# Attention with a routed expert layer: the first norm's variance from squares on ScalarE, and the routing moved in between the pairs of tiles

### What does this kernel compute?

```python
x = x + attention(layernorm(x), ctx, Wq, bq, Wk, bk, Wv, bv)   # softmax over 64 keys
xf = layernorm(x).reshape(T, D)
gates = softmax(xf @ Wg.T); topw, topi = top_k(gates, 2)
e_ord = topi.T.reshape(-1)                     # first choices of all tokens, then second ones
oh = one_hot(e_ord, E)
cnt = (cumsum(oh, 0) - oh)[e_ord]              # place of the token in its expert
within = cnt < C                               # C = 1075
h = gelu(buf @ W1 + b1); y = h @ W2 + b2       # buf: rows by expert and place
x = x + sum over k of topw * within * y        # back at the token
```

### What does the change do?

The statistics instructions on the input are gone. The score matmul gets one more column that yields the negative mean, scaled; ScalarE copies it beside x, and two Square activations per pair, with that column as bias, sum the squared differences to the variance. So the variance of pair s-1 is made in step s, and everything behind it moves back a step: scores are read in s-2, attention is s-3, x1 s-4, and the second half's rows s-5. The scores have two PSUM banks in place of one; x has eight buffers in place of four, and its first eight pairs and the first expert's weights are loaded ahead. The routing of chunks 0 to 2 is done one chunk at a time in steps 9 to 20: choosing and placing in one step, slots and the first one-hot in the next, the second one-hot and the table groups in the two that follow. Only chunk 3 is left behind the steps. The casts of the first expert's weights move from steps 16 and 17 to steps 8 to 15, one each.

```diff
-    KG = KEYS + E
+    KG = KEYS + E + 1
+    XW = ROW + 1
+    XR = 8
+    STEPS = PAIRS + 5
...
-        x_sb = tmp("x_sb", [P, 4, 2, ROW])
+        x_sb = tmp("x_sb", [P, XR, 2, XW])
         xT = tmp("xT", [P, 2, KD, 2 * P])
-        stat1 = tmp("stat1", [P, 2, 2, 6])
-        mv1 = tmp("mv1", [P, 2, 2, 2])
+        squares = tmp("squares", [P, 2, 2, D], BF16)
+        ssq = tmp("ssq", [P, 2, 2])
...
+        def due(s, lag):
+
+            return 0 <= s - lag < PAIRS
+
+        def batch_due(s):
+
+            return s >= 6 and s % 2 == 0
+
+        def routing_due(s, lag):
+
+            chunk, rest = divmod(s - 9 - lag, CH // 2)
+            return chunk if rest == 0 and 0 <= chunk < CHUNKS - 1 else None
...
+            for pair in range(1, XR):
+                load_x(pair, pair)
+            load_w1(0)
+            load_w2(0)
+            load_b2(0, 0)
+            for pair in range(PAIRS):
+
+                sp.wait_ge(x1_made, pair + 1)
+                if pair + XR < PAIRS:
+                    load_x(pair + XR, pair % XR)
+                sp.dma_start(out_pairs[pair], x1[:, pair % 2, :, 0:D]).then_inc(x1_stored[pair % 2], 16)
...
+            pool.memset(a_sb[:, :, :, KG - 1:KG], -float(D) ** -1.5).then_inc(mean_col_made, 1)
...
+                    pool.wait_ge(ssq_made, p + 1)
+                    if p > 1:
+                        pool.wait_ge(scores_read, p - 1)
+                    pool.tensor_scalar(var1[:, r], ssq[:, r], 1.0, EPS, ALU.mult, ALU.add).then_inc(var1_made, 1)
...
+                if due(s, 0):
+                    act.wait_ge(xT_made, s + 1)
+                    if s > 1:
+                        act.wait_ge(scores_made, s - 1)
+                    act.copy(xT[:, s % 2], ps_xT[:].rearrange("p (k t) -> p k t", k=KD)).then_inc(xT_copied, 1)
+                if due(s, 1):
+
+                    p = s - 1
+                    act.wait_ge(xg_copied, p + 1)
+                    if p > 1:
+                        act.wait_ge(var1_made, p - 1)
+                    for t in range(2):
+                        ins = act.activation(squares[:, p % 2, t], x_sb[:, p % XR, t, 0:D], ACT.Square, scale=float(D) ** -0.5, bias=x_sb[:, p % XR, t, ROW:XW], accum_out=ssq[:, p % 2, t:t + 1])
+                    ins.then_inc(ssq_made, 1)
+                if due(s, 2):
+                    p = s - 2
+                    r = p % 2
+                    act.wait_ge(score_scaled, p + 1)
+                    if p > 1:
+                        act.wait_ge(pT_made, p - 1)
+                        act.wait_ge(pinv_made, p - 1)
                     for t in range(2):
                         ins = act.activation(prob[:, r, t], score[:, r, t], ACT.Exp, bias=nmax[:, r, t:t + 1], accum_out=psum_row[:, r, t:t + 1])
                     ins.then_inc(probs_made, 1)
+                if due(s, 5):
+
+                    p = s - 5
+                    act.wait_ge(shift2_made, p + 1)
+                    act.wait_ge(rows_stored[p % 4 // 2], 16 * (p // 4 + 1))
+                    act.activation(rows[:, p % 4, 1], x1[:, p % 2, 1], ACT.Identity, scale=rstd2[:, p % 2, 1:2], bias=shift2[:, p % 2, 1:2]).then_inc(rows1_made, 1)
+                if 4 <= s < 4 + TOP_K:
+                    act.wait_ge(routing_consts, 4)
+                    act.activation(iota_slot[:, s - 4], iota_odd[:], ACT.Copy, scale=(0.5 / P, -0.5 / P)[s - 4]).then_inc(iota_scaled, 1)
+                if batch_due(s):
+                    gate_exp(s // 2 - 2)
+                if routing_due(s, 0) is not None:
+                    copy_counts(routing_due(s, 0))
+                if routing_due(s, 2) is not None:
+                    token_rows(routing_due(s, 2))
+                if 8 <= s < 16:
+                    if s == 8:
                         act.wait_ge(w1_in, 16)
+                    if s == 12:
                         act.wait_ge(w2_in, 16)
+                    (w1_high, w2_high)[s // 4 - 2](0, 0, s % 4)
+                if batch_due(s):
+                    store_rows(s // 2 - 2)
+
+            for s in range(STEPS):
+                step1(s)
+            copy_counts(CHUNKS - 1)
+            token_rows(CHUNKS - 1)
...
-                    for t in range(2):
-                        ins = dve.bn_stats(stat1[:, r, t], x_sb[:, ring, t, 0:D])
-                    ins.then_inc(stats1_made, 1)
...
-                        ins = dve.bn_aggr(mv1[:, r, t], stat1[:, r, t])
...
+                if routing_due(s, 0) is not None:
+                    chunk = routing_due(s, 0)
+                    if chunk == 0:
+                        dve.wait_ge(routing_consts, 12)
+                        dve.wait_ge(iota_scaled, TOP_K)
+                    dve.wait_ge(gexp_made, 2 * chunk + 2)
+                    choose_first(chunk, chunk + 1)
+                    choose_second(chunk, chunk + 1)
+                    routed.append(n)
+                if routing_due(s, 1) is not None:
+                    chunk = routing_due(s, 1)
+                    slots(chunk, chunk + 1)
+                    one_hots(chunk, 0)
+                if routing_due(s, 2) is not None:
+                    one_hots(routing_due(s, 2), 1)
+                if batch_due(s):
...
+            choose_first(CHUNKS - 1, CHUNKS)
+            choose_second(CHUNKS - 1, CHUNKS)
             routed.append(n)
+            slots(CHUNKS - 1, CHUNKS)
             for k in range(TOP_K):
+                one_hots(CHUNKS - 1, k)
...
+                if routing_due(s, 2) is not None:
+                    add_to_table(routing_due(s, 2), 0)
+                if routing_due(s, 3) is not None:
+                    add_to_table(routing_due(s, 3), 1)
+                if routing_due(s, 0) is not None:
+                    place_tiles(routing_due(s, 0))
+                if s == 0:
+                    value_gates()
+                if 1 <= s <= B:
+                    values(s - 1)
+                if s == B + 1:
+                    pe.wait_ge(values_made, 2 * B)
+                    pe.matmul(ps_place[:], zeros_bf[:, 0:P], zeros_bf[:], start=True, stop=False, skip_group_check=True)
+                    pe.matmul(ps_table[:, 0:4 * NT], zeros_bf[:, 0:P], zeros_bf[:, 0:4 * NT], start=True, stop=False, skip_group_check=True)
+                if 4 <= s < PAIRS:
                     keep_warm(7)
...
+            def place_tiles(chunk):
+                pe.wait_ge(route, routed[chunk])
+                if chunk:
+                    pe.wait_ge(counts_copied, chunk)
+                count_tiles(chunk).then_inc(counts_made, 1)
+                rank_in_tile(chunk, chunk + 1)
+                pe.wait_ge(counts_copied, chunk + 1)
+                add_earlier(chunk).then_inc(place_made, 1)
+
+            pe.wait_ge(small_copied, 3)
+            for s in range(STEPS):
+                step1(s)
+            place_tiles(CHUNKS - 1)
             keep_warm(12)
-            pe.wait_ge(route, routed[1])
-            count_tiles(EARLY // CH).then_inc(counts_made, 1)
-            rank_in_tile(EARLY // CH, CHUNKS)
-            add_to_table(0, 1)
-            pe.wait_ge(counts_copied, 2)
-            add_earlier(EARLY // CH).then_inc(place_made, 1)
-            for chunk in range(1, TILES // CH):
-                for k in range(TOP_K):
-                    add_to_table(chunk, k)
-                    keep_warm(3)
+            for k in range(TOP_K):
+                add_to_table(CHUNKS - 1, k)
```

More of the change, by code:

```diff
@@ L98, in xattn_moe @@
         w2_raw = sb("w2_raw", [P, HC, D])
[L99 to L102, removed]
+        w1_hi, w1_lo = [sb("w1_hi0", [P, KD, H], F32R)], [sb("w1_lo0", [P, KD, H], F32R)]
+        w2_hi, w2_lo = [sb("w2_hi0", [P, HC, D], F32R)], [sb("w2_lo0", [P, HC, D], F32R)]
         b2_wide = sb("b2_wide", [P, 2, D])
@@ L324, in load_x @@
             def load_x(pair, ring):
-                sp.dma_start(x_sb[:, ring, :, 0:D], one(x_pairs, pair)).then_inc(x_in[ring], 16)
+                sp.dma_start(x_sb[:, ring, :, 0:D], x_pairs[pair]).then_inc(x_in[ring], 16)
             sp.dma_start(ctx_sb[:], ctx.rearrange("b k c -> (b k) c").rearrange("(n p) c -> p n c", p=P)).then_inc(ctx_in, 16)
@@ L445, in routing_constants, with step1 @@
                     pool.affine_select(out=later[:], in_=later[:], compare_op=ALU.is_gt, fill=0.0, base=0, pattern=[[CH * E, CHUNKS], [CH * E, TOP_K], [1, CH * E]], channel_multiplier=-1).then_inc(routing_consts, 1)
[L447 to L457, removed]
-                    pool.tensor_tensor(rstd1[:, r], var1[:, r], minus_half[:], ALU.pow).then_inc(rstd1_made, 1)
[L459 to L463, removed]
+            def step1(s):
+                if s < 9:
+                    routing_constants(s)
+                if due(s, 1):
[5 more added lines that the diff above has]
+                    pool.tensor_scalar(var1[:, r], ssq[:, r], 1.0, EPS, ALU.mult, ALU.add).then_inc(var1_made, 1)
+                    pool.wait_ge(var1_made, p + 1)
```

(180 more changed lines are left out.)

191 lines of the change are left out of this document (51 added, 140 removed).

### What does the profiler show before the change?

The page is one execution under the profiler, slowest core; times in us unless marked ns, Lnnn a source line. Parts: engine busy times, 40 slices in busy tenths (PEclk is TensorE's granted clock), DMA queues, the critical chain, the costliest instruction groups (busy, mean ns, idle before and its releaser), DMA issues. The chain is left out here.

```text
span 566.0 us, 11428 instructions
## 1 busy us (share of the span) xinstructions
PE 528.6 (93%) x3668; PEld 493.6 (87%) x3669; DVE 332.4 (59%) x948; ACT 236.9 (42%) x529; POOL 260.8 (46%) x308
## 2 busy tenths in 40 slices
PE   6997887999999999999999999999999999999970
PEld 3776765569999999999999999999999999999960
DVE  4588888864565465556645754665566456544420
ACT  1245655323354445344434543453444345443320
POOL 4378665016134545554454455445544545552332
PEclk9999998659999999999999999999999999999995
DMA  6436553105145234522452452245234523221212
GB/s 175 149 112 195 186 167 134 39 1 187 62 112 132 43 53 113 122 53 63 104 124 38 112 131 47 47 112 121 51 77 87 123 43 46 51 43 23 29 19 22
DMA packets 41804, 50.26 MB, mean 89 GB/s; under 512 B 6184, under 2 KB 37512, under 8 KB 41760
## 3 DMA queue, kind: packets, MB, share of 16 engines
q0 software_dynamic: 14944, 18.05, 19.0%
q1 hardware_dynamic: 22592, 27.38, 15.4%
q10 hardware_dynamic: 4224, 4.33, 2.4%
HBM read 32.14 MB, written 17.59 MB: 88 GB/s over the span
## 5 line engine op out<-in xcount | busy, mean ns | idle before, releaser
L526 POOL DMA_INDIRECT out_dram<-y_out,unit_token x72 | 119.3, 1658 | 201.3 <-DMA out_dram<-y_out,unit_token 90.2
L653 ACT ACTIVATE h_f<-bank,b1T 128x384 f32<-128x384 f32 (+1 forms) x192 | 106.8, 559 | 194.5 <-PE bank L1280 188.2
L1020 DVE CAST h_hi<-h_f 128x384 fp32r<-128x384 f32 (+1 forms) x192 | 71.5, 372 | 173.2 <-ACT h_f L653 172.0
L1297 PE MATMUL bank<-w_hi,h_hi 128*128 128x256 f32 (+1 forms) x576 | 164.7, 286 | 0.0
L1298 PE MATMUL bank<-w_lo,h_hi 128*128 128x256 f32 (+1 forms) x576 | 162.4, 282 | 0.0
L1299 PE MATMUL bank<-w_hi,h_lo 128*128 128x256 f32 (+1 forms) x576 | 162.1, 281 | 0.0
L1277 PE MATMUL bank<-in_hi,w_lo 128*128 128x384 f32 (+1 forms) x384 | 126.0, 328 | 0.0
L1280 PE MATMUL bank<-in_lo,w_hi 128*128 128x384 f32 (+1 forms) x384 | 125.5, 327 | 0.0
L1276 PE MATMUL bank<-in_hi,w_hi 128*128 128x384 f32 (+1 forms) x384 | 125.0, 326 | 0.1
L1298 PEld LDWEIGHTS bank<-w_lo,h_hi 128*128 128x128 f32 (+1 forms) x576 | 104.7, 182 | 0.7
L1297 PEld LDWEIGHTS bank<-w_hi,h_hi 128*128 128x128 f32 (+1 forms) x576 | 104.2, 181 | 0.5
(11 more groups left out here) (172 smaller groups left out, 547.3 us busy)
## 6 DMA issues: line engine op xcount, KB each, us to landing
w_raw<-in_L_ffn_W_dram SPq DMA_DIRECT2D x16, 1024.0 KB, 5.5
rows_scratch<-rows ACTq DMA_DIRECT2D x8, 528.0 KB, 3.3
x_sb<-in_x_dram SPq DMA_DIRECT2D x16, 256.0 KB, 3.1
out_dram<-x SPq DMA_DIRECT2D x16, 256.0 KB, 3.2
out_dram<-y_out,unit_token POOLq DMA_INDIRECT x72, 3.9
b_wide<-in_L_ffn_b_dram SPq DMA_DIRECT2D x8, 128.0 KB, 3.2
gathered<-rows_scratch,unit_token POOLq DMA_INDIRECT x63, 3.0
wq_sb<-in_L_xattn_Wq_dram SPq DMA_DIRECT2D x1, 256.0 KB, 3.5
```

Source lines behind the costliest of these rows:

```text
L526: pool.indirect_dma_start(out[:, :], bass.IndirectOffsetOnAxis(ap=unit_token[0:n_rows, u, j:j + 1], axis=0), y_out[0:n_rows, j, :], None, ...
L653: act.activation(h_f32[:, chunk % 3, 0:N], ps_up[chunk % 3][:, 0:N], ACT.Gelu, bias=cols(b1T, HC * e + c, 1)).then_inc(gelu_made, 1)
L1020: dve.tensor_copy(h_hi[u % 2][:, c, 0:N], h_f32[:, chunk % 3, 0:N]).then_inc(h_hi_made, 1)
L1297: pe.matmul(to, hi, w2_hi[par][:, c, :], start=(c == 0), stop=False)
```

### How fast was the old version?

| | |
|---|---|
| median of 3 runs (lowest, highest) | 569.25 us (569.23, 569.48) |
| the profiled execution's own time | 567.89 us |
| its span in the profile | 566.0 us |
| busy in the span: TensorE, VectorE, ScalarE, GpSimd | 528.6, 332.4, 236.9, 260.8 us |
| VectorE's first x1 shown in step 16 | 84.08 us after the start |
| slot table ready (last instruction that makes it) | 124.71 us after the start |
| mean granted TensorE clock, 100 to 120 us and 120 to 140 us | 0.58 and 0.82 of full speed |

### What did the forecast say?

VectorE was taken to set the pace before the slot table, TensorE the unchanged expert stage. Last gate maximum 7 to 11 us later, tail 11 to 12 shorter, start 1 to 2 saved: net about 2.5 earlier, 566.5 us; range 559.5 to 572.5.

### Faster or slower?

Run time went up by 3.3%.

The changed kernel takes 587.8 us (median of 4 runs, 587.67 to 588.26) against 569.33 us for the kernel before (569.23 to 569.48, 4 runs): 1.0326 times as long, 95% interval 1.0308 to 1.0344. That is 18.5 us slower. The profiled execution took 587.76 us, with a span of 586.0 us. The profiled execution of the kernel before was 1.4 us under its median (567.89 us, span 566.0), so the two traces lie 20.0 us apart.

A forecast was written before the change was run, and what follows sets the result against it.

The forecast's parts named there:

- the pace outside routing: Pairs before the slot table: about 4 us each; VectorE's work falls from 3.7 to 2.8, ScalarE's rises from 2.4 to 3.6.
- the tail: From last gate maximum to slot table: 26.25 us falls to about 14.5, so 11 to 12 us go.
- steps 9 to 15: Steps with routing between the pairs: about 4.8 us in place of 4; with the drain, last gate maximum 7 to 11 us later.
- a chunk's 6: VectorE's routing work per chunk, some 6 us: choosing 2.3, slots about 1, two one-hot groups of about 1.4 each.
- a drain one step longer: The end of the pair pipeline, one step longer: about 4 us more before the last gate maximum.
- eight x buffers: At the start of the kernel: more buffers for x should give back 1 to 2 us.
- strongest way to the other side: Routing between pairs stalls TensorE and ScalarE, three chunks cost over 5 us each, end about 572 us; slower had 0.24.
- a ring only for the softmax and the row scaling: Outside routing: softmax and row scaling still wait on VectorE's x1 of the next pair; pace hardly changes from 4 us.

### Why was the prediction wrong?

The main cause of the 18.5 us: with the routing put in between the pairs, TensorE, ScalarE and VectorE wait for each other in a ring inside a step and work one after the other, at 7.21 us per pair in place of 4.21. With the same work in the steps in another order (gates and routing one step later, every piece of routing a step behind what it reads) the kernel took 567.13 us in place of 587.8, level with the kernel before (ratio 0.9993). With the routing put back behind the pairs, and the rest of the change kept, the pace was 4.32 us per pair.

**That VectorE sets the pace, and that without the statistics the pace outside routing hardly changes: the outcome was right, the reason stays open.** The squares cost ScalarE 0.51 us each, near the 0.61 us that was taken for them. With the routing put back behind the pairs VectorE's work from 60 to 80 us fell from 18.29 to 12.02 us, ScalarE's rose from 12.14 to 16.57 us, and the pace was 4.32 us per pair against 4.21. So the 1 us taken from VectorE per pair was not a gain; no run took it away without giving it to ScalarE.

**That the tail, from the last gate maximum (VectorE's first instruction for the gates of the last tiles) to the slot table, would fall from 26.25 us to about 14.5: right.** It measured 13.4 us, so this term gave the 11 to 12 us that it was to give, and more (12.8).

**That steps 9 to 15 would take about 4.8 us each, and the last gate maximum come 7 to 11 us later: this step failed.** From x1 (input plus attention, VectorE's first work in a step) of step 9 to that of step 16 (53.90 to 104.97 us) it was 7.3 us a step, and the last gate maximum came 32.4 us later. The prediction gave no working for the 4.8 us; its own figures make 4.3 us of VectorE's work (2.8 a pair and a quarter of a chunk's 6), so 0.5 us was left for waits, and TensorE's wait in each placing, which it named, had no price in the sum. It went wrong because a step's length here is not the largest of the three sums but, in every second step, the sum of three stretches on three engines: in the step from 90.45 to 101.35 us of its trace, 3.5 us of TensorE, 3.6 us of ScalarE and 3.6 us of VectorE. VectorE worked only 9.83 of 20 us in 60 to 80 us, so a sum of work does not show it. The other part of the term, 4 us for a drain one step longer, was near: with the routing put back behind the pairs the last gate maximum came 3.1 us later than before (101.53 against 98.46).

**That eight x buffers would give 1 to 2 us back: not seen as a gain, and not tested alone.** A pair now passes through one step more, and x1 of pair 5 came at 53.90 us against 51.06.

**The prediction's strongest way to the other side (slower had a chance of 0.24) named the right stalls, and a price far too small.** It said that routing between the pairs might stall TensorE and ScalarE, at over 5 us a chunk, and end at 572 us. By its own terms three chunks at 5 us and a drain of 4 us, less the 11 to 12 us of the tail, end at 576 to 577 us: the drain is missing in it. Against the kernel with the routing put back behind the pairs, the last gate maximum came 29.3 us later (130.82 against 101.53), 9.8 us for each of three chunks. What was not counted is that the stalls close a ring; the prediction spoke of a ring only for the softmax and the row scaling that wait for x1. The gate maximum of an even step waits for rows that ScalarE scales at the end of that same step; ScalarE's step begins with probabilities that TensorE transposes; and TensorE gets to them only after a placing or a table group that waits for VectorE or ScalarE of the step before.

What each link carried: gates and routing one step later alone gave 577.06 us; routing by finished steps alone 574.15 us (in a variant whose table was not whole); both 567.13 us. The squares, put back as statistics on VectorE with the ring left as it was, were worth about 6 us (581.83 us): they lengthen ScalarE's part of each turn by about a microsecond. TensorE's clock, which fell to 0.67 in 60 to 80 us and to 0.50 later, is a smaller part: by an estimate from matmuls whose time at both levels stands in the trace (scores 1.82 and 1.01 us, seven fillers 1.67 and 0.94 us) it cost some 6 of the 32.4 us. With both reorderings it still fell to 0.50 in 100 to 120 us, while the time was back.

### What carries over to other kernels?

Before moving work into a pipelined step, write down for each engine what its first and last instruction in the step wait for, and which step made it; if following these waits leads back to the same step, the step costs the sum of the engines and not the fullest one. Read it from the waits: low busy shares on all engines and large waits that form a circle are its mark. Let a piece of side work read only what an earlier step has finished, and put a result that another engine waits for ahead of the side work in the same queue.

### What did the runs show of the hardware?

The variant with the routing put back behind the pairs (576.8 us) paid 6.8 us in the expert stage, whose code is unchanged (440.0 us from its first expert matmul to the end, against 433.2). TensorE's waits there, 180 to 560 us:

```profile
PE bank L1260 <- issue: 3.8, 2, 2.1
PE bank L1283 <- issue: 1.1, 1, 1.1
```

The two waits of L1260 come at 250.47 and 357.86 us, about one turn of the loop over the experts apart; the six other kernels have none. The waits shown make 4.9 of the 6.8 us. The instruction queue in the DMA part of the page, first of this variant, then of the kernel after:

```profile
q8 instruction: 35, 0.57, 0.4%
```

```profile
q8 instruction: 17, 0.28, 0.2%
```

It fetched 35 packets of instructions where all others fetched 17, so the loop's code seems to have been fetched again in some turns. The Trainium skill, page "Runtime: NRT & Kernel Launch", section "Instruction fetch mechanics", says that a taken branch to a target outside the loaded window forces a fetch before execution goes on; the counts agree with it. That the place of the loop in the program decides it wasn't tried.
